# Four layers on one core: sums of code jumps in PSUM, two sets of indicators, quarter splits, and key and value loads on ScalarE's queue

## The chip, the core and the metric

The kernel runs on one core of a Trainium2 chip, as one launch. The core's engines (TensorE or PE, VectorE or DVE, ScalarE or ACT, GpSimd or POOL, and SyncE or SP, which mostly issues DMAs) each work through a list of their own in order and meet only at semaphores. The metric is the device time of the launch in microseconds; the median over the runs counts.

## The reference

x has 8 batches of 128 tokens of 512 features. Four residual layers follow: a linear layer with a per-batch low-rank adapter, a second one of the same kind (adapter scaled by 2), a linear layer whose weight is quantised to a codebook of 8 values, and paged attention with 32 query heads, 8 key heads and head size 128 over 512 cached and 128 new keys.

```python
x = x + (x @ W0.T + b0 + (x @ A0[id].T) @ B0[id].T)
x = x + (x @ W1.T + b1 + 2 * (x @ A1[id]) @ B1[id])
# third layer
lora_delta = lora_B @ lora_A * (32 / 64)
cb = codebook / max(abs(codebook)); scale = exp(scale_log)      # one scale for each row and 128 columns
normalized = (weight + lora_delta) / scale
quantized = cb[searchsorted((cb[:-1] + cb[1:]) * 0.5, normalized, side='left')]
w_eff = (quantized - normalized + normalized) * scale + lora_delta
x = x + x @ w_eff.T
# fourth layer: q, k, v = x @ Wq.T, x @ Wk.T, x @ Wv.T; rmsnorm and rope on q and k;
# pages of the cache gathered by block_table, invalid keys at -1e30, softmax, probs @ v, @ Wo.T
x = x + attention(x)
```

All is float32. The kernel gets there with products in three parts: each operand is split in a high part (rounded to float32r) and a low part (operand minus high), and a product is hi x hi + hi x lo + lo x hi.

## The kernel before

**The front** covers the three linear layers, for 1024 tokens in two halves of 512 (even and odd numbers g: groups 0, 1 are the first layer, 2, 3 the second, 4, 5 the third). A group has four chunks o of 128 output features; `chunk(g, o)` is 12 matmuls of 512 columns into one of six PSUM banks, `hidden(g)` 12 matmuls of the adapter's first factor, `adapter(g, o)` 3 of the second. The identity is added to the weights (`w0_eye`, `w1_eye`), so that the residual comes with the product. After each group ScalarE writes the high part (`rows_high`) and VectorE the low part (`rows_low`) of the new x. Transposes and small products use two banks in turn, `misc_bank` (pq and pkv), in the order of `JOB`.

The weight of the third layer is made beside this, 128 rows k at a time: TensorE's `lora_delta(k)`, ScalarE's `delta_half(k)`, GpSimd's `normalise(k)` and `thresholds(k)`, which writes seven indicators (normalized > threshold) into `over`; VectorE's `sum_jumps(k)` adds the code's jumps times these seven in `code`, `quantised(k)` forms the effective weight in delta, TensorE turns it (`weff(k)`) and ScalarE and VectorE split it (`weff_high`, `weff_low`). `over` has one set, so indicator t of row block k waits until sum t of block k - 1 is done. GpSimd also makes the rotary angles (`angles`) and tables (`rope_tables`), the low part of the second half of x and of w1, and the low part of the first key head's weights in seven pieces (`w0_low`, L338), of which four are needed by the first projection. `normalise(0)` waits for `scale_known`, a reciprocal on VectorE (`scales_known`).

**Attention** goes over 64 units u (8 key heads x 8 batches) in 66 periods j (`PERIODS`), written out by hand for each engine: in period j unit j has its scores and softmax, unit j - 1 its transposed probabilities (ph, pl) and product with the values, unit j - 2 its output product, and unit j + 1 its projections. Each period splits keys and values of a unit: `k_high` and `v_high` on ScalarE, `k_low` and `v_low` on GpSimd, from the single buffers k_raw and v_raw. `v_high(j)` stands near the start of period j on ScalarE, ahead of `o_high(j - 2)`.

**DMA.** SyncE's list has the loads of the front, then 128 page copies (256 KB each, from the cache to kv_batch in HBM, each behind a `value_load` of the page's number): 64 before the first period and the others in periods 0 to 5, 12 in each but the second (`PAGES_BY`). In the loop it issues per period, in this order: v_load(j), k_load(j + 1), mask_load(j + 1), the pages, x_load(j + 3), w_load(j - 1). A key load is 2048 pieces of 128 B, a value load 512 of 512 B. k_load(u) for u < 8 waits for that batch's 16 pages. mask_load(j + 1) waits until VectorE's `mask_max` is done with unit j - 1. ScalarE issues seven loads at the start only. Lines: page copies L50 and L51, keys L56, values L62, x L243, mask L249, w L267.

## Time and profile before

| | |
|---|---|
| median of 3 runs | 1283.62 us (1280.13 to 1283.71) |
| the profiled execution | 1282.66 us, span 1280.8 us |
| PE, DVE, ACT, POOL busy | 94%, 76%, 65%, 47% of the span |
| PE matmuls | 6848, 1207.0 us |
| DMA | 151.87 MB, queue q1 (SyncE's) 41.3% of 16 engines |
| chain that ended last | PE 79%, POOL 9%, SPq 4% |

"Busy" is the share of the span in which an engine runs an instruction that the profile counts; issuing a DMA is not counted and has rows of its own under SPq or ACTq. The shares are means over stages with different limits, so the stage has to be read, not the total. The span is from the first to the last instruction; 1.86 us of the execution lie outside it.

### The profile page before, as it was taken

The numbers are of one execution on the slowest core, as the hardware profiler recorded it, in microseconds if no ns is written. First come the engines' busy times: TensorE is split into PE (matmuls) and PEld (weight loads), VectorE is DVE, ScalarE is ACT, GpSimd is POOL, SyncE is SP. The second block draws the span as 40 slices with busy tenths as digits, with TensorE's granted clock in tenths as the row PEclk, the third lists the DMA queues.
The fourth block names the chain that finished last, engine by engine and source line by source line (L and its number), as shares of the span: only waits on it lengthen the run. The fifth ranks groups of instructions, "written<-read, shape, count | busy, mean of one in ns | idle before, by whom it ended". The sixth has DMA issues, their size and how long they took to land.

```text
span 1280.8 us, 22255 instructions
## 1 busy us (share of the span) xinstructions
PE 1207.0 (94%) x6848; PEld 1043.3 (81%) x6848; DVE 976.6 (76%) x2003; ACT 830.2 (65%) x2251; POOL 596.4 (47%) x669
## 2 busy tenths in 40 slices
PE   6697887879999999999999999999999999999997
PEld 3575776768888888888888888888888888888885
DVE  4686255658888888888888888888888888887775
ACT  3212575557777777777777777777777777776663
POOL 3999633334444444444444444444444444443330
PEclk9888998989999999999999999999999999999998
DMA  7576487773333333333343333333333333332310
GB/s 239 181 243 181 145 232 212 203 199 103 104 103 104 103 96 94 88 87 102 104 103 104 103 98 99 92 87 89 104 103 104 104 104 98 98 87 77 91 50 25
DMA packets 209720, 151.87 MB, mean 119 GB/s; under 512 B 139834, under 2 KB 179003, under 8 KB 207555
## 3 DMA queue, kind: packets, MB, share of 16 engines
q1 hardware_dynamic: 208402, 148.08, 41.3%
q10 hardware_dynamic: 880, 1.32, 0.3%
q8 instruction: 56, 0.92, 0.3%
q0 software_dynamic: 320, 1.05, 0.2%
q14 instruction: 62, 0.50, 0.1%
HBM read 144.11 MB, written 39.86 MB: 144 GB/s over the span
## 4 chain that ended last, share of the span: by engine, by line
PE 79%; POOL 9%; SPq 4%; issue 3%; DMA 2%; DVE 2%; ACT 1%; ACTq 0%; DVEq 0%; POOLq 0%
PE pt L884 10%; PE po L738 6%; PE py L738 5%; PE py L740 5%; PE py L739 5%; PE sc L739 5%; PE sc L738 5%; PE sc L740 5%; PE po L740 5%; PE po L739 5%; PE pq L740 4%; PE pq L738 4%; PE pq L739 4%; POOL over L399 4%; PE pkv L740 2%
## 5 line engine op out<-in xcount | busy, mean ns | idle before, releaser
L501 ACT ACTIVATE ph<-pt 128x512 fp32r<-128x512 f32 x320 | 189.9, 594 | 119.5 <-PE py L740 85.4
L1016 DVE TENSOR_TENSOR pl<-pt,ph 128x512 fp32r<-128x512 f32 x320 | 218.4, 682 | 44.6 <-ACT ph L501 44.3
L1279 DVE SCALAR_TENSOR_TENSOR acc<-po,inv_total,acc 128x512 f32<-128x512 f32 x256 | 191.0, 746 | 8.7 <-PE po L740 6.8
L738 PE MATMUL sc<-kh,qh 128*128 128x320 f32 x512 | 163.7, 320 | 3.5 <-DVE ql L1016 2.3
L406 POOL TENSOR_SCALAR k_mean<-sums 128x1 f32<-128x1 f32 x64 | 12.2, 191 | 322.2 <-ACT squares L577 322.1
L739 PE MATMUL sc<-kl,qh 128*128 128x320 f32 x512 | 158.8, 310 | 0.0
L740 PE MATMUL sc<-kh,ql 128*128 128x320 f32 x512 | 158.3, 309 | 0.0
L1204 DVE CUSTOM_DVE_ANT_0 probs<-sc,mask_u 128x640 f32<-128x640 f32 x128 | 104.7, 818 | 61.4 <-PE sc L740 61.4
L1204 DVE CUSTOM_DVE_ANT_0 w_first<-sc,mask_u 128x640 f32<-128x640 f32 x128 | 104.7, 818 | 55.4 <-PE sc L740 55.4
L738 PE MATMUL po<-w_half,oh 128*128 128x512 f32 x256 | 114.3, 446 | 25.3 <-DVE ol L1016 22.5
L438 POOL TENSOR_TENSOR vl<-v_raw,vh 128x512 fp32r<-128x512 f32 x64 | 83.2, 1300 | 111.7 <-ACT vh L501 111.7
L624 ACT ACTIVATE probs<-probs,shift,q_scale 128x640 f32<-128x640 f32 x128 | 118.1, 923 | 4.2
L624 ACT ACTIVATE w_first<-w_first,shift,q_scale 128x640 f32<-128x640 f32 x128 | 118.1, 923 | 4.3
L427 POOL TENSOR_TENSOR w_first<-w_first 128x512 f32<-128x512 f32 x64 | 82.8, 1293 | 80.0 <-DVE w_first L1220 80.0
L738 PE MATMUL pq<-w_half,x_unit 128*128 128x512 f32 x256 | 112.5, 440 | 0.0
L432 POOL TENSOR_TENSOR kl<-k_raw,kh 128x512 fp32r<-128x512 f32 x64 | 82.8, 1294 | 57.3 <-ACT kh L501 57.3
L738 PE MATMUL py<-ph,vh 128*128 128x512 f32 x256 | 106.5, 416 | 0.0
L738 PEld LDWEIGHTS sc<-kh,qh 128*128 128x128 f32 x512 | 96.5, 189 | 9.0 <-DVE ql L1016 2.5
L740 PE MATMUL pq<-w_half,x_unit 128*128 128x512 f32 x256 | 102.7, 401 | 0.0
L739 PE MATMUL po<-w_half,oh 128*128 128x512 f32 x256 | 101.9, 398 | 0.0
L740 PE MATMUL po<-w_half,ol 128*128 128x512 f32 x256 | 101.9, 398 | 0.0
L739 PE MATMUL pq<-w_half,x_unit 128*128 128x512 f32 x256 | 101.4, 396 | 0.0
(272 smaller groups left out, 3362.5 us busy)
## 6 DMA issues: line engine op xcount, KB each, us to landing
kv_batch<-in_pages SPq DMA_DIRECT2D x128, 256.0 KB, 3.3
x_unit<-x_parts SPq DMA_DIRECT2D x62, 512.0 KB, 3.6
w_raw_u<-in_w_units SPq DMA_DIRECT2D x56, 320.0 KB, 4.2
mask_u<-mask_rows SPq DMA_DIRECT2D x64, 256.0 KB, 3.3
k_raw<-kv_batch SPq DMA_DIRECT2D x64, 256.0 KB, 5.2
v_raw<-kv_batch SPq DMA_DIRECT2D x64, 256.0 KB, 4.7
x_parts<-parts SPq DMA_DIRECT2D x6, 512.0 KB, 5.1
w_first<-in_w_units SPq DMA_DIRECT2D x1, 2560.0 KB, 10.0
```

The lines of the kernel that those rows point to most:

```text
L427: pool.tensor_tensor(qr[:, :, :], q1[:, :, :], q2[:, :, :], ALU.add).then_inc(S["q_roped"], 1)
L432: pool.tensor_tensor(kl[:, u % 2, 0:L], k_raw[:, :], kh[:, u % 2, 0:L], ALU.subtract)\
L438: pool.tensor_tensor(vl[:, u % 2, :, :], v_raw[:, :, :], vh[:, u % 2, :, :], ALU.subtract)\
L501: return act.activation(dst, src, ACT.Copy, **kw)
L624: act.activation(probs[p][:, h, :], probs[p][:, h, :], ACT.Exp, bias=shift[:, p, h:h + 1], scale=q_scale[:, p, h:h + 1], accum_out=total[: ...
L738: pe.matmul(bank, hi, mhi, start=first, stop=False)
L739: pe.matmul(bank, hi, mlo, start=False, stop=False)
L740: return pe.matmul(bank, lo, mhi, start=False, stop=last)
L884: mm = pe.transpose(pt[:, k % 2, h * T:(h + 1) * T], probs[u % 2][:, h, n * P:(n + 1) * P], ident[:, :])
L1016: return dve.tensor_tensor(dst, src, hi, ALU.subtract)
L1204: dve.tensor_tensor_reduce(out=probs[p][:, h, :].rearrange("p (s k) -> p s k", s=2), in0=sc[:, :, 0:KH], in1=mask_u[:, p, :].rearrange("p ...
L1279: dve.scalar_tensor_tensor(out=acc[:, u % B, :], in0=po[:, :], scalar=inv_total[:, u % 2, h:h + 1], in1=acc[:, u % B, :], op0=ALU.mult, op ...
```

## The change

- `code` is no longer a tile in SBUF but the PSUM bank pkv. `misc_bank` is then pq alone; the delta products D1 and D3 use pkv before the first sum, and each other job of `JOBS` waits until the job before it has been taken from the bank.
- `over` has two sets, the second laid over xs (the raw x), used in turn. Indicator t of block k waits for the sum of block k - 2; block 1 waits until xs has been split.
- The splits of the second half of x and of w1 are made in quarters (one of four 128-row blocks at a time), the high part on ScalarE as before and the low part on VectorE instead of GpSimd.
- `k_load` and `v_load` are issued by ScalarE: k_load(0) behind weff_high(3), v_load(0) before k_squares(0), k_load(1) behind q_high(0), and in the loop v_load(j + 1) behind softmax(j, 1) and k_load(j + 2) before softmax(j, 3). SyncE's loop keeps mask, pages, x and w.
- SyncE's first loads have a new order: after x come the page numbers, w2, b0, w1, b1, lens, and last the inputs of the rotary tables. ScalarE loads slog before the lora factors.
- The orders of the four engines in the front are new. GpSimd: scale, adapter rows, normalise 0, 1, thresholds 0, angles, normalise 2, thresholds 1, normalise 3, thresholds 2, 3, tables, w0_low 0 to 6. TensorE: the first chunks of block 0 of x, all four delta products, the other first chunks, then groups 1 to 4 interleaved with hidden, adapter and weff, chunk(5, 0) behind the first projection. VectorE begins with the splits of w0 and x and then makes the adapter rows and the codes; each set's sum stands in two parts (four and three indicators), with rows_low one chunk at a time between. ScalarE's high parts follow the same pattern, with the sines behind rows_high(2, 1) and the pieces of w0_high among the last chunks.

```diff
-            over = sb("over", [P, NCODE - 1, DM])
-            code = sb("code", [P, DM])
+            over = [sb("over", [P, NCODE - 1, DM])]
+            sb("gap0", [P, DM])
...
+        over.append(xs[:, :, :].rearrange("p c t -> p (c t)")[:, 0:(NCODE - 1) * DM]
+                    .rearrange("p (t i) -> p t i", t=NCODE - 1))
...
-        misc_bank = [pq[:, :], pkv[:, :]]
+        misc_bank, code = pq[:, :], pkv[:, :]
...
-            def k_load(u):
-                if there(u):
-                    if u < B:
-                        sp.wait_ge(S[f"pages{u}"], 16 * NPP)
-                    wait(sp, "k_lo", u)
-                    load_keys(sp, u, kv_batch, k_raw).then_inc(S["ld_k"], 16)
-
-            def v_load(u):
-                if there(u):
-                    wait(sp, "v_lo", u)
-                    load_values(sp, u, kv_batch, v_raw).then_inc(S["ld_v"], 16)
...
+            sp.dma_start(page_ids[:, :], table).then_inc(S["ld_table"], 16)
+            sp.dma_start(w2n, w2.rearrange("(k p) i -> p k i", p=P)).then_inc(S["ld_w2"], 16)
+            sp.dma_start(bias[:, 0, :], b0).then_inc(S["ld_bias"], 16)
+            sp.dma_start(w1_raw[:, :, :], w1_t.rearrange("(c p) o -> p c o", p=P)).then_inc(S["ld_w1"], 16)
+            sp.dma_start(bias[:, 1, :], b1).then_inc(S["ld_bias"], 16)
+            sp.dma_start(len_row_i[:, :], lens.rearrange("o b -> b o")).then_inc(S["ld_lens"], 16)
             sp.dma_start(lens_i[:, :], lens.partition_broadcast(P)).then_inc(S["ld_trig"], 16)
             sp.dma_start(invf[:, :], inv_freq.partition_broadcast(P)).then_inc(S["ld_trig"], 16)
-            sp.dma_start(w2n, w2.rearrange("(k p) i -> p k i", p=P)).then_inc(S["ld_w2"], 16)
-            sp.dma_start(bias[:, 0, :], b0).then_inc(S["ld_bias"], 16)
...
-            sp.wait_ge(S["w1_lo"], 1)
+            sp.wait_ge(S["w1_lo"], C)
...
                 if j > 0:
-                    v_load(j)
-                    k_load(j + 1)
                     mask_load(j + 1)
...
+                if k == 1:
+                    pool.wait_ge(S["x_lo"], C)
+                    pool.wait_ge(S["x1_lo"], C)
                 for t in range(NCODE - 1):
-                    wait(pool, "coded", CODED * (k - 1) + t + 1 if k else 0)
-                    pool.tensor_scalar(over[:, t, :], w2n[:, k, :], thr[:, t:t + 1], None, ALU.is_gt)\
+                    wait(pool, "coded", CODED * (k - 2) + t + 1 if k >= 2 else 0)
+                    pool.tensor_scalar(over[k % 2][:, t, :], w2n[:, k, :], thr[:, t:t + 1], None, ALU.is_gt)\
                         .then_inc(S["over_done"], 1)
...
-            pool.wait_ge(S["x1_hi"], 1)
-            minus(parts[:, 1, :, HALF:TOK], xs[:, :, HALF:TOK], parts[:, 0, :, HALF:TOK]).then_inc(S["x1_lo"], 1)
+            scales()
             adapter_rows(1)
-            pool.wait_ge(S["ld_w2"], 16)
-            pool.wait_ge(S["scale_known"], 1)
             normalise(0)
+            normalise(1)
             thresholds(0)
...
-            pool.wait_ge(S["w1_hi"], 1)
-            minus(w1_split[:, 1, :, :], w1_raw[:, :, :], w1_split[:, 0, :, :]).then_inc(S["w1_lo"], 1)
-            normalise(1)
+            angles()
+            normalise(2)
             thresholds(1)
-            normalise(2)
+            normalise(3)
             thresholds(2)
-            pool.wait_ge(S["ld_trig"], 16 * 4)
-            angles()
-            normalise(3)
             thresholds(3)
             rope_tables()
-            w0_low()
-            pool.memset(power[:, :], -0.5).then_inc(S["ready"], 1)
-            pool.wait_ge(S["ready"], 1)
-            pool.memset(mask_u[:, :, L:KEYS], 0.0).then_inc(S["zeroed"], 1)
+            w0_low(0)
...
+            attention_consts()
...
+            def x1_high(c):
+                act.wait_ge(S["ld_x1"], 16)
+                copy(parts[:, 0, c, HALF:TOK], xs[:, c, HALF:TOK]).then_inc(S["x1_hi"], 1)
+
+            def w1_high(c):
+                act.wait_ge(S["w1_eye"], c + 1)
+                copy(w1_split[:, 0, c, :], w1_raw[:, c, :]).then_inc(S["w1_hi"], 1)
...
+            def k_load(u):
+                if there(u):
+                    if u < B:
+                        act.wait_ge(S[f"pages{u}"], 16 * NPP)
+                    wait(act, "k_lo", u)
+                    load_keys(act, u, kv_batch, k_raw).then_inc(S["ld_k"], 16)
+
+            def v_load(u):
+                if there(u):
+                    wait(act, "v_lo", u)
+                    load_values(act, u, kv_batch, v_raw).then_inc(S["ld_v"], 16)
+
+            def first_keys():
+
+                act.wait_ge(S["weff_done"], C)
+                act.wait_ge(S["mask_sent"], 16)
+                k_load(0)
+
...
                 softmax(j, 1)
+                v_load(j + 1)
...
+                k_load(j + 2)
                 softmax(j, 3)
...
+                if name in ("D1", "D3"):
+                    wait(pe, "delta_done", m - 1)
+                    return code
+                if m > 0:
+                    pe.wait_ge(S[taken(JOBS[m - 1])[0]], taken(JOBS[m - 1])[1])
...
+            def first_chunks(c):
+                pe.wait_ge(S["x_lo"], c + 1)
+                pe.wait_ge(S["wl_lo"], c + 1)
+                for o in range(C):
+                    base(0, o, c)
...
+            def x1_low(c):
+                dve.wait_ge(S["x1_hi"], c + 1)
+                low(parts[:, 1, c, HALF:TOK], xs[:, c, HALF:TOK], parts[:, 0, c, HALF:TOK]).then_inc(S["x1_lo"], 1)
+
+            def w1_low(c):
+                dve.wait_ge(S["w1_hi"], c + 1)
+                low(w1_split[:, 1, c, :], w1_raw[:, c, :], w1_split[:, 0, c, :]).then_inc(S["w1_lo"], 1)
...
-            def sum_jumps(k):
+            def rows_low(g, o):
+                dve.wait_ge(S["xh_new"], 4 * g + o + 1)
+                dve.scalar_tensor_tensor(out=parts[:, 1, o, half(g)], in0=chunk_bank[(4 * g + o) % 6],
+                                         scalar=bias[:, g // 2, o:o + 1], in1=parts[:, 0, o, half(g)],
+                                         op0=ALU.add, op1=ALU.subtract).then_inc(S["xl_new"], 1)
+
+            def sum_jumps(k, first, last):
                 n, done = (NCODE - 1) * k, CODED * k
-                dve.wait_ge(S["over_done"], n + 1)
-                wait(dve, "weff_done", k)
-                dve.tensor_scalar(code[:, :], over[:, 0, :], jump[:, 0:1], cb[:, 0:1], ALU.mult, ALU.add)\
-                    .then_inc(S["coded"], 1)
-                for t in range(1, NCODE - 1):
+                if first == 0:
+                    if k == 0:
+                        dve.wait_ge(S["delta_done"], C)
+                    wait(dve, "weff_done", k)
+                    dve.wait_ge(S["over_done"], n + 1)
+                    dve.tensor_scalar(code, over[k % 2][:, 0, :], jump[:, 0:1], cb[:, 0:1], ALU.mult, ALU.add)\
+                        .then_inc(S["coded"], 1)
+                for t in range(max(first, 1), last):
                     dve.wait_ge(S["over_done"], n + t + 1)
                     dve.wait_ge(S["coded"], done + t)
-                    dve.scalar_tensor_tensor(out=code[:, :], in0=over[:, t, :], scalar=jump[:, t:t + 1], in1=code[:, :],
+                    dve.scalar_tensor_tensor(out=code, in0=over[k % 2][:, t, :], scalar=jump[:, t:t + 1], in1=code,
                                              op0=ALU.mult, op1=ALU.add).then_inc(S["coded"], 1)
 
             def quantised(k):
                 done = CODED * k
                 for step, op in ((NCODE - 1, ALU.subtract), (NCODE, ALU.add)):
                     dve.wait_ge(S["coded"], done + step)
-                    dve.tensor_tensor(code[:, :], code[:, :], w2n[:, k, :], op).then_inc(S["coded"], 1)
-                dve.wait_ge(S["coded"], done + CODED)
+                    dve.tensor_tensor(code, code, w2n[:, k, :], op).then_inc(S["coded"], 1)
+
+            def scaled(k):
+                dve.wait_ge(S["coded"], CODED * (k + 1))
...
+            x1_low(1)
+            x1_low(2)
             x_low(2)
+            x1_low(3)
+            scales_known()
             x_low(3)
+            mask_values()
+            w1_eye(0)
+            adapter_a_low(0)
```

## Rows read from the trace of the kernel before

**Rows 1.** Windows: span, busy PE, PEld, DVE, ACT, POOL (count), clock, DMA share, GB/s.
```profile
231.00:253.00 22.00, 18.43 (x104) 15.93 (x103) 13.48 (x30) 12.35 (x34) 7.61 (x9) 0.92 0.68 199
253.00:276.00 23.00, 18.95 (x105) 16.44 (x105) 13.57 (x30) 12.36 (x34) 7.62 (x9) 0.93 0.81 222
297.00:314.00 17.00, 17.00 (x104) 14.98 (x103) 14.10 (x30) 12.25 (x34) 7.68 (x9) 1.00 0.37 98
```

**Rows 2.** Chain of waits, 0 to 320 us: start, duration, what.
```profile
29.07 4.56 POOL parts L338
...
36.35 1.31 POOL acc L390
...
39.30 12.22 POOL over L399 x7
51.52 4.46 POOL w_split L338
...
117.83 12.01 POOL tabs L383 x16
129.84 12.05 POOL w_half L338 x7
...
142.66 0.59 POOL k_rstd L409
```

**Rows 3.** The tile v_raw, 150 to 300 us: waits until (us, times), landing times.
```profile
  DMA v_raw<-kv_batch: 24.2, 6
...
DMA to landing us min/median/max: 4.7/5.9/7.2
```

**Rows 4.** Timeline of SyncE's queue in the ramp: start, duration, line, transfer.
```profile
255.03 0.46 SPq L56 DMA_DIRECT2D k_raw<-kv_batch  x1
255.54 4.46 SPq L249 DMA_DIRECT2D mask_u<-mask_rows  x1
260.75 14.27 SPq L51 DMA_DIRECT2D kv_batch<-in_pages  x12
275.13 0.51 SPq L243 DMA_DIRECT2D x_unit<-x_parts  x1
275.69 0.43 SPq L267 DMA_DIRECT2D w_raw_u<-in_w_units  x1
```

**Rows 5.** Timelines of both DMA-issuing queues at the start of the run.
```profile
3.14 1.79 SPq L275 DMA_DIRECT2D xs<-in_x_t  x2
...
3.27 1.54 ACTq L653 DMA_DIRECT2D lbt<-in_lora_b_t  x1
```

**Rows 6.** Timeline of ScalarE in a steady period; in brackets the idle time before.
```profile
618.41 0.28 ACT L577 ACTIVATE squares<-pkv 128x128 bf16<-128x128 f32 x1 [0.91 <-PE pkv L740]
...
624.06 0.62 ACT L501 ACTIVATE kh<-k_raw 128x512 fp32r<-128x512 f32 x1
...
626.61 0.60 ACT L501 ACTIVATE ph<-pt 128x512 fp32r<-128x512 f32 x1 [0.70 <-PE py L740]
```

**Rows 7.** Timeline of SyncE's queue in the steady part.
```profile
608.98 0.33 SPq L243 DMA_DIRECT2D x_unit<-x_parts  x1
...
625.86 0.33 SPq L243 DMA_DIRECT2D x_unit<-x_parts  x1
```

**Rows 8.** The tile over: durations in ns (min/median/max) of its instructions.
```profile
L399 POOL TENSOR_SCALAR over<-acc,thr x28: 1555/1568/2082, 39.3 to 114.6; 128x512 f32<-128x512 f32 x28
L1150 DVE SCALAR_TENSOR_TENSOR code<-over,jump,code x24: 750/994/4976, 45.0 to 116.2; 128x512 f32<-128x512 f32 x24
```

**Rows 9.** Timeline of VectorE in the front.
```profile
23.86 0.25 DVE L1087 RECIPROCAL rscale<-scale 128x16 f32<-128x16 f32 x1
29.53 4.65 DVE L1016 TENSOR_TENSOR bl<-acc,bh 128x512 fp32r<-128x512 f32 x1 [5.41 <-ACT bh L501]
...
75.14 0.74 DVE L1137 SCALAR_TENSOR_TENSOR parts<-py,bias,parts 128x512 fp32r<-128x512 f32 x1
```

**Rows 10.** Window with the tile pt alone: one chunk of 12 matmuls.
```profile
135.00:137.90 2.90, 2.88 (x12) 2.06 (x11) 0.00 (x0) 0.00 (x0) 1.00 0.19 75
```

More of the change, by code:

```diff
@@ L928, in _ @@
+            first_chunks(2)
+            first_chunks(3)
             adapters(0)
-            pe.wait_ge(S["x1_lo"], 1)
             chunk(1, 0)
             hidden(0)
+            hidden(1)
+            adapter(0, 0)
+            adapter(0, 1)
+            adapter(0, 2)
+            adapter(0, 3)
+            adapters(1)
             chunk(1, 1)
-            for o in range(C):
-                adapter(0, o)
-            hidden(1)
             chunk(1, 2)
-            adapters(1)
+            chunk(1, 3)
@@ L958, in _ @@
-            pe.wait_ge(S["xl_new"], 12)
-            for o in range(C):
-                if o >= 2:
-                    weff(o)
-                pe.wait_ge(S["weff_lo"], o + 1)
-                chunk(4, o)
-            pe.wait_ge(S["xl_new"], 16)
-            chunk(5, 0)
+            hidden(2)
+            chunk(2, 0)
+            chunk(2, 1)
+            adapter(2, 0)
+            adapter(2, 1)
+            chunk(2, 2)
+            hidden(3)
+            chunk(2, 3)
+            weff(0)
+            adapter(2, 2)
```

382 lines of the change are left out of this document (233 added, 149 removed).

## The prediction, made before the changed kernel ran

> **What bounds the kernel now.** I read the windows first, then the chain of waits, then the DMA queue and one steady period. The windows split the run in three. From about 297 us on, TensorE is busy without a gap (17.00 of 17.00 us) and the DMA engines are at 0.37; between about 190 and 297 us TensorE leaves a sixth of its time idle and the DMA engines are at 0.68 to 0.81 [rows 1]. Before 150 us comes the front, three linear layers and a table, with one unit of attention not yet begun.
>
> In the front the chain of waits is GpSimd's. It begins its first long subtraction at 29.07, normalises the first row of w2 at 36.35, and from there has no gap until the first key's inverse root at 142.66 [rows 2]: 106.3 us. Its pieces are four sets of seven indicators, one split of w1 (4.46), the angles, the tables (12.01) and the seven low halves of the first weights (12.05).
>
> In the second stretch, which I call the ramp, ScalarE waits for v_raw: 24.2 us in six waits, with 5.9 us from issue to landing [rows 3]. The DMA queue of SyncE shows why. One lap of it has no idle time: values, keys (255.03), mask (255.54, and this issue lasts 4.46 us), 12 page copies in 14.27, x_unit at 275.13, the weights at 275.69, and only then the next value load [rows 4]. So a lap is some 21.6 us where TensorE needs 16.9: in the steady part x_unit is issued every 16.88 us [rows 7]. In those steady periods SyncE has room and TensorE sets the pace.
>
> **Front, the start.** GpSimd loses the split of the second half of x (4.56) and the wait that stood before it, and the split of w1 (4.46) [rows 2]. VectorE takes both, in quarters. What now starts normalise(0) is scales_known, which stands on VectorE behind the table of codes and behind the quarters of x. In the trace the table is done and the reciprocal starts at 23.86 [rows 9]; the four splits of x and w0 ahead of it come earlier now, since ScalarE no longer stands behind the delta products between them, but x1_low(3) waits for x1_high(3) behind delta_half(3), and so for four lora products and the first 12 matmuls. I put normalise(0) at 25.0. It would be 29 if ScalarE reached the second half of x no sooner than now [rows 2], and some 3 us before 23.86 if the table came sooner and the quarters of x cost nothing (an estimate; w2 must have landed too). I take the value near the 23.86 row, as the same small operations lead to it. Gain here: 36.35 - 25.0 = 11.3 us.
>
> **Front, the rest of GpSimd.** Of the 106.3 us, 4.46 go with w1. The indicator sets: 28 instructions, median 1568 ns, up to 2082; VectorE's sums over them run 750 to 4976 ns [rows 8]. The spread is contention: a VectorE operation with both inputs in SBUF stood 4.65 us while GpSimd's 4.56 us subtraction ran, and one with an input in PSUM took 0.74 beside a running indicator [rows 9]. The first set took 12.22 [rows 2] against 7 x 1.555 = 10.9 undisturbed. With the sums in PSUM this meeting is gone in three sets (the last ran clean), up to 3.8 us; the quarters of w1 and the hidden and adapter splits still meet GpSimd. The bounds are 0 and 3.8, I take 2.5. GpSimd's remaining list is then 106.3 - 4.46 - 2.5 = 99.3 us, and the inverse root comes at 25.0 + 99.3 = 124.3 instead of 142.66: 18.3 us earlier.
>
> The Trainium skill states the port rule in "SBUF — State Buffer", section on contention: the pair of ports that VectorE and GpSimd share is locked for a whole instruction. By that rule the quarters on VectorE, two inputs in SBUF each, can also hold GpSimd up; if all eight did for their 0.68 us, 5 us of the gain would be lost.
>
> **Does anything else in the front come later than GpSimd?** Two sets of indicators and the angles between them take away GpSimd's waits for VectorE. By the list above the last indicator is out at about 97. Behind it stand the rest of the sum, quantised and scaled (about 4.5 us), four transposes, a copy and a low half (2), one chunk of 12 matmuls at 2.88 [rows 10] and the first splits of x (1): about 109. The linear chain itself, hidden and chunk products of 2.88 us each in the new order, comes to chunk(4,1) at about 103 if each waits for the rows that it names. The first projection needs w0_lo(4), which GpSimd gives at about 118. So some 8 us of slack cover the TensorE order, the single misc bank and the quarter splits; these I cost at nothing, and beyond 8 us of lateness they cost one for one. SyncE's pages of the first four batches start 10 us earlier (the table of pages is now the sixth load instead of the last), so they end about 109 as well, before they are needed.
>
> **The ramp.** Keys and values leave SyncE's queue. What stays of a lap: 15.0 for the pages with their address loads, x_unit 0.57, weights 0.5, mask 0.45 if it no longer stands behind the keys' descriptors, together 16.5 against a period of 16.88 [rows 4, 7]. ScalarE issues v_load(j+1) in mid-period, right ahead of the ph copy of [rows 6] and more than half a period before vh needs it, with 5.9 to land [rows 3]: the 24.2 us of waits go. Next in line is the DMA work: 0.68 x 22 and 0.81 x 23 are 33.6 us for two laps [rows 1], 16.8 a lap, so at a pace of 16.9 the 16 engines are nearly full and landings grow. k_load(j+2) is issued at about 616.3 in the steady part (before the last softmax, 1.2 us long, that ends 0.91 ahead of 618.41) for a kh copy at 624.06, so 7.7 us ahead, where it had 13.8 (1.3 us behind x_unit at 608.98) [rows 6, 7]; and k_load(7) needs the last page, issued about when ScalarE gets there. I charge 4.6 us for both, about 0.7 in each of five laps and 1 for the last page; bounds 0 and 15 (below). Ramp: 24.2 - 4.6 = 19.6 us.
>
> **Steady part.** ScalarE now issues two DMAs in each period. Their durations on SyncE are 0.42 to 0.46 [rows 4]. The value load stands before the ph copy that had 0.70 us of idle time; the key load before the last softmax of the unit, behind which ScalarE idles 0.91 [rows 6]. Both fit. Cost 0; bounds 0 and 0.9 a period. The end of the kernel is untouched.
>
> Sum, against the profiled execution (1282.66, span 1280.8): 1282.66 - 18.3 - 19.6 = 1244.8. That execution lies 0.96 below the median, within the spread of the runs; I forecast 1245.
>
> **Rivals.**
> (a) The keys' descriptors hold SyncE back whoever issues them. For: the mask behind the keys lasts 4.46, and at the start of the run SyncE's and ScalarE's issues stall together, 3.14 + 1.79 = 4.93 and 3.27 + 1.54 = 4.81 [rows 4, 5]. Against: each had six or seven issues of its own out by then, so each may be held by its own queue. Then a lap stays 16.5 + 4.0 = 20.5 in four laps, SyncE falls 4 x 3.6 = 14.5 us behind, and k_load(7) on ScalarE waits for the last page by that much. Ramp gain 19.6 - 14.5 + 3 (no DMA crowding) = 8.1; time 1256. The Trainium skill says in "Perfetto Trace Analysis", section on hardware DMA instructions, that the descriptor generator is shared and locked by one sequencer at a time; the trace can't tell this from (a)'s other reading.
> (b) The new order is late somewhere in the front: VectorE has 8 more splits (5.4 us) and each of its waits now stands before rows that TensorE needs. If the first projection comes at 127 instead of 118, the front gives 9 and the time is 1254.
> (c) Slower: the two issues land on ScalarE's path in each period, and with them the ph copies that feed TensorE. All 0.94 us in 58 undisturbed periods are 54 us: 1245 + 54 = 1299. From 38.6 / 58 = 0.67 us a period it is a loss. For: ScalarE is 12.25 of 17 us busy [rows 1] and gives TensorE its operands. Against: the gaps in [rows 6].
> (d) Nothing: the gains are eaten, 1280 to 1287.
>
> **Numbers.** Forecast 0.60, own range 1237 to 1252; still better than that 0.06; (a) 0.15; (b) 0.10; (c) 0.07; (d) 0.02. Range 1236 to 1258. What 0.3% (about 4 us) can tell: faster 0.91, same 0.02, slower 0.07.
>
> **What would show it.** The inverse root of the first key (POOL k_rstd) near 124; indicator sets of 10.9 to 11.5 us; normalise(0) at 25; the linear chain ready before the fourth low half of the weights. In the ramp: no wait of ScalarE for v_raw, mask issues of 0.4 instead of 4.5 to 5.3, periods of 17 to 18 us. In (a) the page or mask issues right behind ScalarE's key load are long. In the steady part x_unit every 16.88 us; at 17.2 or more (c) is at work. The forecast is wrong if steady periods lengthen, or if GpSimd shows new waits between 25 and 124.

## The result, and the profile after

The changed kernel takes 1231.6 us (median of 4 runs, 1229.29 to 1231.94) against 1283.7 (4 runs, 1280.13 to 1286.77): ratio 0.959, 95% interval 0.956 to 0.962. It gains 52 us where 39 were forecast, and the time lies below the range of 1236 to 1258. The profiled execution has 1231.31 us and a span of 1229.6.

Page of the kernel after: parts 1, 3 and 4, cut.

```profile
PE 1192.1 (97%) x6848; PEld 1034.5 (84%) x6848; DVE 969.8 (79%) x2011; ACT 831.8 (68%) x2257; POOL 581.5 (47%) x667
...
q1 hardware_dynamic: 42514, 114.52, 28.9%
q10 hardware_dynamic: 166768, 34.88, 13.7%
...
PE 90%; POOL 5%; DVE 2%; ACT 1%; issue 1%; DMA 1%; ACTq 0%; DVEq 0%; POOLq 0%
```

TensorE's share of the chain went from 79 to 90%, GpSimd's from 9 to 5, and SyncE's queue (SPq, 4% before) is no longer in it. Most packets now belong to q10, ScalarE's queue, although it carries 35 of 152 MB: the keys and values are the small pieces.

A good way to split a gain is to take one marker that both kernels have and subtract its start times. I took k_rstd(0), the first inverse root of a key, and the first, eighth and last of the 64 reciprocals inv_total, one per unit:

| stretch of the span | before | after | change | forecast |
|---|---|---|---|---|
| start to k_rstd(0) | 142.66 | 118.35 | -24.3 | -18.3 |
| k_rstd(0) to the first reciprocal | 28.30 | 29.35 | +1.05 | 0 |
| ramp, seven intervals | 143.2 | 118.5 | -24.7 | -19.6 |
| next 55 intervals | 928.7 | 928.4 | -0.3 | 0 |
| last interval | 15.0 | 12.4 | -2.6 | 0 |
| after the last reciprocal | 22.9 | 22.6 | -0.3 | 0 |
| span | 1280.8 | 1229.6 | -51.2 | -37.9 |

**The front.** Chain of waits and GpSimd's timeline of the kernel after, from which the terms of [rows 2] can be read again (start, duration, what; in the timeline also line and operands).

```profile
18.09 0.69 DVE parts L1114
...
18.96 1.31 POOL acc L348
...
20.57 1.44 POOL acc L350
...
22.10 1.55 POOL acc L389
```

```profile
28.52 11.53 POOL L403 TENSOR_SCALAR over<-acc,thr 128x512 f32<-128x512 f32 x7
...
57.86 10.82 POOL L403 TENSOR_SCALAR xs<-acc,thr 128x512 f32<-128x512 f32 x7
...
71.56 11.13 POOL L403 TENSOR_SCALAR over<-acc,thr 128x512 f32<-128x512 f32 x7
82.67 10.79 POOL L403 TENSOR_SCALAR xs<-acc,thr 128x512 f32<-128x512 f32 x7
...
105.67 11.91 POOL L326 TENSOR_TENSOR w_half<-w_first,w_half 128x768 fp32r<-128x768 f32 x7
...
118.35 0.58 POOL L419 TENSOR_TENSOR k_rstd<-k_mean,power 128x1 f32<-128x1 f32 x1
```

VectorE's timeline just before the first normalise step:

```profile
18.09 3.70 DVE L1114 TENSOR_TENSOR parts<-xs,parts 128x512 fp32r<-128x512 f32 x6
21.71 0.25 DVE L1185 RECIPROCAL rscale<-scale 128x16 f32<-128x16 f32 x1
```

The first normalise step starts at 22.10 (36.35 in [rows 2]); VectorE's reciprocal ends at 21.96 and GpSimd's own gathers of the adapter rows at 22.01, so the two inputs come almost together. From there GpSimd has no gap, as before, and its list lasts 96.25 us (106.3 before). The two names, over and xs, are the two sets. With the first projection TensorE still waits for GpSimd. The chain shows it idle from 107.42 to 112.88 without naming what ends the wait; by the program it is w0_lo(4), the fourth low part of the first weights.

```profile
107.42 5.45 issue
112.88 0.55 PE pkv L813
```

The sums that read the sets, by tile (ns, min/median/max), beside [rows 8], where one had a median of 994 and a maximum of 4976:

```profile
L1258 DVE SCALAR_TENSOR_TENSOR pkv<-over,jump,pkv x12: 747/756/757, 32.2 to 82.7; 128x512 f32<-128x512 f32 x12
```

**The ramp.** SyncE's queue in one lap, the kernel after, to be laid beside [rows 4]:

```profile
212.44 0.42 SPq L254 DMA_DIRECT2D mask_u<-mask_rows  x1
213.62 14.34 SPq L51 DMA_DIRECT2D kv_batch<-in_pages  x12
228.06 0.52 SPq L248 DMA_DIRECT2D x_unit<-x_parts  x1
228.63 0.42 SPq L260 DMA_DIRECT2D w_raw_u<-in_w_units  x1
```

The mask's issue lasts 0.42 us instead of 4.46, and pages, x, weights and mask need 15.7 us of a lap of 16.8 (mask to mask, 212.44 to the next at 229.21). The windows of the ramp, the kernel after (columns as in [rows 1]):

```profile
198.00:215.00 17.00, 17.00 (x103) 14.96 (x102) 14.09 (x30) 12.34 (x35) 7.66 (x9) 1.00 0.87 276
215.00:232.00 17.00, 17.00 (x103) 14.98 (x102) 14.10 (x30) 11.32 (x34) 7.63 (x9) 1.00 0.92 290
...
231.00:253.00 22.00, 22.00 (x136) 19.57 (x135) 17.43 (x39) 15.27 (x43) 8.99 (x12) 1.00 0.51 134
```

TensorE is busy without a gap, at the full clock (granted 0.92 and 0.93 in [rows 1]), in the first two windows with the DMA engines at 0.87 and 0.92. The tile v_raw, 125 to 250 us, beside [rows 3]: the line of waits for the DMA is gone, and the landings have become shorter.

```profile
  ACT vh L505: 6.0, 5
...
DMA to landing us min/median/max: 3.4/4.2/5.3
```

The keys do wait a little now. Below, a key load on ScalarE's queue, and ScalarE's waits for the keys from 100 to 300 us (engine, tile, line, releaser, sum in us, times, longest):

```profile
213.54 0.37 ACTq L56 DMA_DIRECT2D k_raw<-kv_batch  x1
ACT kh L505 <- DMA k_raw<-kv_batch: 2.8, 2, 1.6
```

The load of 213.54 is also the test of rival (a): SyncE issues pages right behind it, from 213.62 on, and they take 14.34 us for twelve, much as in the kernel before (14.27 in [rows 4]); none of the 128 page issues of this kernel lasts over 0.75 us.

### The profile page after: what moved, and what is told of

Read it like the earlier page. It is cut to its first block, busy times and chain, and to the rows that moved or that the text cites. A ratio compares the mean times of both kernels' runs of the same rounds, so it can differ in the third digit from the quotient of the medians.

```text
span 1229.6 us, 22271 instructions
## 1 busy us (share of the span) xinstructions
PE 1192.1 (97%) x6848; PEld 1034.5 (84%) x6848; DVE 969.8 (79%) x2011; ACT 831.8 (68%) x2257; POOL 581.5 (47%) x667
## 3 DMA queue, kind: packets, MB, share of 16 engines
q0 software_dynamic: 320, 1.05, 0.2%
## 4 chain that ended last, share of the span: by engine, by line
PE 90%; POOL 5%; DVE 2%; ACT 1%; issue 1%; DMA 1%; ACTq 0%; DVEq 0%; POOLq 0%
PE pt L979 11%; PE sc L813 6%; PE sc L814 6%; PE sc L815 6%; PE py L813 6%; PE py L815 6%; PE py L814 6%; PE po L813 6%; PE po L815 5%; PE po L814 5%; PE pq L815 5%; PE pq L813 5%; PE pq L814 5%; PE pkv L813 2%; PE pkv L815 2%; PE pkv L814 2%
## 5 line engine op out<-in xcount | busy, mean ns | idle before, releaser
L813 PE MATMUL pq<-w_half,x_unit 128*128 128x512 f32 x256 | 111.9, 437 | 0.0
L815 PE MATMUL pq<-w_half,x_unit 128*128 128x512 f32 x256 | 101.9, 398 | 0.0
L814 PEld LDWEIGHTS sc<-kl,qh 128*128 128x128 f32 x512 | 96.6, 189 | 5.5
```

What stands on the lines that cost most here:

```text
L813: pe.matmul(bank, hi, mhi, start=first, stop=False)
L814: pe.matmul(bank, hi, mlo, start=False, stop=False)
L815: return pe.matmul(bank, lo, mhi, start=False, stop=last)
```

## The experiments

Each kernel was timed in three or more rounds beside the kernel before on the same chip; the kernel before had medians of 1281.3 to 1285.8 us in these sets, so differences under some 2 us between sets are not read. A profile has a scatter of its own: experiments 5 and 8 leave the code of the ramp as it is in the kernel after, apart from a wait in the front, and their ramps last 116.9 to 119.7 us beside its 118.5, the fifth interval 17.8 to 19.9 beside its 17.7.

**1. The kernel after, with keys and values back on SyncE.**

```diff
-            v_load(0)                  # ScalarE's list, also k_load(0), k_load(1)
-                v_load(j + 1)          # and k_load(j + 2)
+                    v_load(j)          # SyncE's list, ahead of mask_load(j + 1)
+                    k_load(j + 1)
```

> The kernel after, with the loads of keys and values back on SyncE at their old places. My theory: the queue part alone is worth 24.5 us in the ramp (the seven intervals of inv_total shrank from 143.2 to 118.7 us) and 3.1 us at the end, and the rest of the gain is the front's 23.3 us. So this kernel should take 1231.6 + 27.6 = about 1259 us, with k_rstd(0) still at about 118.4 us, ramp intervals of 22 to 25 us again, mask issues of 4 to 5.4 us behind the keys, and the last interval 15.0 us. The rival on record, that the descriptors hold SyncE whoever issues, would leave it at 1232; a front that feeds part of the ramp's gain (the earlier start meets other transfers) would put it 3 us or more to either side of 1259.

Measured: 1258.6 us (1258.1 to 1264.1). k_rstd(0) at 119.4, ramp intervals 16.9, 17.4, 25.4, 21.0, 23.7, 21.5, 16.9 (142.7 us), last interval 14.9. So the queue part is worth 27.0 us in the kernel after, 24.2 of them in the ramp and 2.5 in the last interval, and the rival of the shared generator would have left this kernel where the kernel after is.

**2. The kernel before, with both loads on ScalarE.**

```diff
-                    v_load(j)          # SyncE's list
-                    k_load(j + 1)
+                v_load(j + 1)          # ScalarE's list, behind softmax(j, 1)
+                k_load(j + 2)          # before softmax(j, 3)
```

> The kernel before, with the loads of keys and values alone moved to ScalarE, at the places that the change gives them. If front and queue add up: 1283.7 - 27.6 = about 1256 us, k_rstd(0) at 142.7 us as before, ramp intervals near 17 us, masks issued in 0.3 to 0.5 us. If my forecast's 19.6 us for this part were its real worth and the rest came from the front, about 1264 us. If the place of the first loads matters (they now wait for the last high part of the folded weight), score(0) is late by the wait and the time is 2 us or more above 1256.

Measured: 1254.2 us (1253.4 to 1256.8), k_rstd(0) at 142.46, ramp 117.1 us, last interval 12.4. The queue part alone gives 29.1 us, and adding the front to it another 22.6; from the other side the front gives 24.7 and the queue 27.0. The two parts add up to within 2 us. Here too the windows of the ramp have PE 22.00 of 22.00 us, now at the place where [rows 1] has 18.43:

```profile
231.00:253.00 22.00, 22.00 (x133) 19.40 (x133) 18.62 (x40) 15.94 (x49) 10.39 (x13) 1.00 0.89 279
```

**3. The keys alone, and the values alone, on ScalarE.** The first kernel is the kernel before with only k_load moved as in experiment 2 (v_load, which stays, then holds the wait for the unit's pages itself), the second with only v_load moved.

> The kernel before, with the keys alone on ScalarE and the values left on SyncE at their place behind the store (they now wait themselves for the unit's pages to be written, as the keys' load did ahead of them). With the values alone on ScalarE the gain was 15.3 us (1268.0 us), with both 29.2 us (1254.2 us). Theory A: it is the number of 4 us stalls per lap of SyncE's list that counts; each of the two loads makes one, so keys alone give 14 to 15 us as well (about 1268.5 us), with the stall now on the instruction behind the values. Theory B: what counts is the keys' stall alone, and moving the keys gives 20 us or more (1263 us or less). The end's 3 us stay in this kernel in both, since the values still stand behind a store.

> The kernel before, with the values alone on ScalarE and the keys left on SyncE. ScalarE no longer waits for the values (24.2 us of waits in six laps before), but the pages and the mask still stand behind the keys on SyncE: a lap of SyncE's list in the ramp holds 14.3 us for the pages, 4.5 us for the mask and 2 us for the rest, 20.8 us. If that list bounds a lap, the waits move to the keys or the next x and the intervals stay at 20 to 21 us: a gain of 5 to 9 us, about 1276 us. If only the place of the values' issue at the end of that list was at fault, the intervals fall to 17 us and the time to about 1259 us.

Measured: keys alone 1262.7 us (1259.7 to 1264.1), a gain of 23.1 against the runs beside it; values alone 1268.0 (1264.9 to 1269.8), a gain of 15.3. The keys' gain is what theory B of the first text says (20 us or more), and the values' result lies between the two of the second text. The sum of both, 38.4, exceeds the 29.1 that they give together, so each takes away something of the same list. SyncE's queue shows what is different about the keys. With the values on ScalarE (first fence) the mask behind the keys still takes 5.27 us; with the keys on ScalarE (second fence) the mask behind the values takes 0.53:

```profile
249.31 0.39 SPq L56 DMA_DIRECT2D k_raw<-kv_batch  x1
249.75 5.27 SPq L249 DMA_DIRECT2D mask_u<-mask_rows  x1
255.78 14.23 SPq L51 DMA_DIRECT2D kv_batch<-in_pages  x12
```

```profile
237.20 0.38 SPq L62 DMA_DIRECT2D v_raw<-kv_batch  x1
237.64 0.53 SPq L249 DMA_DIRECT2D mask_u<-mask_rows  x1
238.92 14.52 SPq L51 DMA_DIRECT2D kv_batch<-in_pages  x12
```

Both loads carry 256 KB, but the keys make 2048 packets and the values 512: ScalarE's queue counts 132976 packets with the keys alone in it and 34672 with the values alone, 880 of them from the start's loads. So the stall goes with the many small packets and not with the load or its bytes; number and size of the packets change together here and are not told apart. Theory A (one stall per load) is refuted, and so is B's claim that the keys' stall alone counts. That the values alone still gain 15.3 us I read so: on SyncE they stand at the end of a lap that is 22 us long and are used at once; issued half a period ahead by ScalarE they are there in time until SyncE's list falls a whole period behind, and the intervals are 16.9, 22.3, 24.5 and 18.2 in laps 3 to 6 instead of 24.7, 21.8, 22.6 and 21.7. Of the last interval's 2.6 us, the values have all (12.4 with the values moved, 14.9 with the keys alone).

**4. The sums back in SBUF.** The kernel after with a tile in SBUF for the running sum; the delta products keep their two banks.

```diff
-        misc_bank, code = pq[:, :], pkv[:, :]
+        misc_bank, d_bank, code = pq[:, :], pkv[:, :], code_tile[:, :]   # code_tile lies in SBUF
```

> The kernel after, with the running sum of code values (code) in SBUF as before, so that VectorE's two adapter sums per code read and write SBUF while GpSimd makes the indicators. Theory: the sums in PSUM are what took GpSimd's indicator sets from 12.2 and 12.5 us to 11.5 and 11.1 us (3.05 us in the whole list from the normalise step on), because the sums in SBUF stretch (0.99 us median, up to 4.98 us in the kernel before, 0.75 us after). Then k_rstd(0) comes 2.5 to 4 us later and the time is 1234 to 1236 us. Rival: the sets became faster for another reason (two sets, so that no multiplication waits on a sum), and this kernel is at 1231.6 us within 0.5.

Measured: 1238.7 us (1235.7 to 1240.3); k_rstd(0) at 125.22, 6.9 us later. The mechanism is right, and its size is about twice what I expected (2.5 to 4 us). VectorE's sums by tile:

```profile
L1258 DVE SCALAR_TENSOR_TENSOR gap<-over,jump,gap x12: 739/1172/1346, 32.1 to 86.3; 128x512 f32<-128x512 f32 x12
L1258 DVE SCALAR_TENSOR_TENSOR gap<-xs,jump,gap x12: 743/994/1770, 64.3 to 98.7; 128x512 f32<-128x512 f32 x12
```

GpSimd's list from the normalise step (22.32) is 102.9 us instead of 96.25. Only 2.5 of the 6.65 lie in the four sets (46.77 against 44.27 us). The rest is in GpSimd's other work beside VectorE's sums, quantised() and the scaling of code, which use the tile too: the angles take 1.9 us more (16.8 for 14.9), the tables 1.1 (single ones 1.19 for 0.74), the normalise steps 0.7 and nws 0.5 (1.09 for 0.54).

```profile
86.23 12.48 POOL L403 TENSOR_SCALAR xs<-acc,thr 128x512 f32<-128x512 f32 x7
98.79 1.09 POOL L369 TENSOR_SCALAR nws<-nw 128x128 f32<-128x128 f32 x1
...
101.74 1.19 POOL L374 TENSOR_TENSOR tabs<-cosv,nw 128x256 f32<-128x256 f32 x1
```

**5. One set of indicators.**

```diff
-        over.append(xs[...])                          # the second set
+        over.append(over[0])
-  wait(pool, "coded", CODED * (k - 2) + t + 1 if k >= 2 else 0)
+  wait(pool, "coded", CODED * (k - 1) + t + 1 if k >= 1 else 0)
```

> The kernel after, with one set of indicators instead of two: each indicator of chunk k then waits until VectorE has added the one of chunk k-1. Theory: GpSimd makes a set in about 11 us and VectorE adds it in 15 x 0.75 = 11.3 us, close behind it; the first indicator of a set would wait only where VectorE is late (its sums share VectorE with quarter splits and the fold). I expect waits of 1 to 5 us in all on GpSimd, and 1232.5 to 1237 us. Rival: the sums run so close behind that a second set is worth nothing, 1231.6 us within 0.5.

Measured: 1231.9 us (1229.4 to 1233.5), k_rstd(0) at 118.12, and no wait of GpSimd for a sum between 22 and 118 us. The rival holds: at 0.76 us a sum and 1.56 an indicator, VectorE is always through with a set before GpSimd comes back to it. The second set is worth nothing in this kernel.

**6. The quarter splits back on GpSimd.**

```diff
-            x1_low(c)        # VectorE, c = 0..3, likewise w1_low(c)
+  minus(parts[:, 1, c, HALF:TOK], ...)                # GpSimd, ahead of normalise(0)
+  minus(w1_split[:, 1, c, :], ...)                    # GpSimd, behind thresholds(0)
```

> The kernel after, with the low parts of the second tokens and of the second layer's weights back on GpSimd (four subtractions of 0.6 to 1.0 us ahead of the normalise step, four of about 1.1 us in its list), VectorE without them. Theory: GpSimd's list from the normalise step to the last table is the front's chain without a gap, so all that is put into it is paid: about 8 to 9 us, k_rstd(0) at 126 to 127 us, time about 1240 us. Rival: the 5.45 us for which TensorE stands idle before project_kv(0) and the start's slack hide part of it: 1234 us or less.

Measured: 1244.4 us (1242.7 to 1245.9), k_rstd(0) at 130.96, 12.6 later. GpSimd's list is the front's chain, and more is paid than the instructions: the x quarters put off the normalise step by 4.4 us (26.51), and the w1 quarters take 9.9, as GpSimd waits there for ScalarE's high parts:

```profile
43.85 2.53 POOL L326 TENSOR_TENSOR w_split<-w_raw,w_split 128x512 fp32r<-128x512 f32 x2
50.36 1.50 POOL L326 TENSOR_TENSOR w_split<-w_raw,w_split 128x512 fp32r<-128x512 f32 x1 [3.98 <-ACT w_split L511]
52.52 1.29 POOL L326 TENSOR_TENSOR w_split<-w_raw,w_split 128x512 fp32r<-128x512 f32 x1 [0.66 <-ACT w_split L511]
```

The sum of the two is 14.3; 1.7 us of it come back, 1.1 of them in the angles behind, which run less disturbed (13.8 instead of 14.9). Of the front's 24.7 us, the sums in PSUM (experiment 4, 7.1) and the quarters on VectorE (12.8) make 19.9 if they add up; no run takes back the rest of the front alone, the new orders and the first loads.

**7. The store behind the loads.** The kernel before; on SyncE the store of a finished block moves from ahead of v_load(j) to behind mask_load(j + 1).

> The kernel before, with the store of a finished block moved on SyncE from ahead of the values' load to behind the mask's load. Theory: the last lap's 2.6 us (15.0 against 12.4 us between the last two inverses) and the 0.5 us around it came from the store that stands in front of the values' load, which waits for its block and so holds the values back. This kernel should take 1280.5 us (3 us less), the ramp and k_rstd(0) unchanged. Rival: those 3 us come from keys and values in one queue with the stores, whichever stands first: 1283.6 us.

Measured: 1279.9 us (10 runs, 1276.1 to 1282.3) against 1284.2 (13 runs), ratio 0.9969, interval 0.9954 to 0.9984, so 2 to 6 us. The last interval is 12.4 instead of 15.0 us, ramp (143.0) and front (142.65) are unchanged. SyncE's timeline near the end, first the kernel before, then this one:

```profile
1242.85 0.35 SPq L272 DMA_DIRECT2D out_x<-acc  x1
1243.24 0.43 SPq L62 DMA_DIRECT2D v_raw<-kv_batch  x1
```

```profile
1230.17 0.37 SPq L62 DMA_DIRECT2D v_raw<-kv_batch  x1
1242.57 12.74 SPq L272 DMA_DIRECT2D out_x<-acc  x2
```

The last values' load was issued 13 us late in the kernel before, because the store in front of it waited for its block. The change mends this by the way, as it takes the values out of that queue.

**8. More issues on ScalarE.** The kernel after with two more small loads in each period from the ninth unit on, and then with one, right behind the keys.

```diff
+                spare_load(j)          # 128x16, nobody reads it
                 v_load(j + 1)
...
+                spare_load(j)
                 k_load(j + 2)
```

> The kernel after, with two more small loads (128x16, into a tile that nothing reads) issued by ScalarE in each period from the ninth unit on, one ahead of the values' load and one ahead of the keys' load. Theory: an issue costs ScalarE 0.37 to 0.39 us and is covered by its 32% of idle time, so TensorE's period stays 16.87 us and the time within 1 us of 1231.6. Rival: ScalarE's list is close enough to TensorE's that 0.75 us a period more is partly paid: 0.2 to 0.75 us x 56 periods, 11 to 42 us more (1243 to 1274 us).

```diff
                 k_load(j + 2)
+                spare_load(j)
```

> The kernel after, with one more small load (128x16, into a tile that nothing reads) issued by ScalarE right behind the keys' load in each period from the ninth unit on. In the kernel before the mask's issue of SyncE took 4.5 to 5.4 us behind the keys' load of 2048 pieces, after 0.32 to 0.53 us with the keys in another queue. Theory: it is the queue's own room that the keys fill, so the next issue in the same queue stands 4 us, now on ScalarE, with the fourth head's softmax behind it; that delays TensorE by 1 to 4 us in each of 56 periods: 1290 to 1450 us. If the stall is there but the softmax has 4 us of slack, the issue shows 4 us and the time stays below 1240. Rival: the stall in the kernel before came from the pages' packets in front of the keys (in the ramp alone), and this issue takes 0.4 us: 1231.6 us within 1.

Measured: 1230.7 us (1229.6 to 1231.7) with the two ahead, and 1236.6 (1234.9 to 1237.8) with the one behind. The same small issue, by its tile (ns, min/median/max), ahead and behind:

```profile
L606 ACTq DMA_DIRECT2D spare<-in_w_units x112: 334/352/353, 272.3 to 1203.9; - x112
```

```profile
L606 ACTq DMA_DIRECT2D spare<-in_w_units x56: 352/1654/3307, 281.1 to 1210.6; - x56
```

Two issues more, 0.7 us a period, cost nothing, so rival (c) of the forecast was far from deciding. Behind the keys the issue takes 1.65 us in the median, with no pages near and on the other engine: the stall stays in the queue that the 2048 packets are in. The 4 us that I expected are the ramp's, where 12 pages stood ahead of the keys too; that the pages make the difference is my reading, no run takes them away alone. And ScalarE covers most of it: its waits there add up to 93.6 us, 1.7 in each (below, from the engine's list of waits), of which 5 reach the end; so the time is that of the case that I had put below 1240 us, with a shorter stall than its 4 us.

```profile
ACT shift L508 <- issue: 93.6, 54, 3.2
```

**9. More bytes in the ramp.** The kernel after with one more copy in each of the first seven units, from the weights to DRAM that nothing reads.

```diff
+                spare_copy(j)          # w_units[0:2], or [0:4]
                 v_load(j + 1)
```

> The kernel after, with one more copy of 640 KB (two weight pieces of 128x640, from DRAM into DRAM that nothing reads) issued by ScalarE ahead of the values' load in each of the first seven units. The windows of the ramp show a DMA share of 0.83 to 0.92 at 255 to 290 GB/s. Theory A (my forecast's charge): at that share the engines are full, 640 KB at 290 GB/s are 2.2 us, and they are paid in the four laps that still copy pages: 4 to 10 us more (1236 to 1242 us), with waits for values or keys. Theory B: loads are issued so far ahead that later landings reach nobody; the share rises towards 1.0 and the ramp's seven intervals stay at 118.5 us: 1231.6 us within 1.5.

> The same with 1280 KB a copy (four weight pieces). At 290 GB/s these are 4.4 us a lap on top of laps that are 0.83 to 0.92 full of 16.9 us, so 1.7 to 3 us a lap more than the engines hold. Theory A: 10 to 25 us more (1242 to 1257 us). Theory B: the queues run behind by 7 to 12 us over four laps and catch up where the pages end (share 0.5 and less from 232 us on), and only the last pages and the loads behind them are late: 0 to 5 us more.

Measured: 1232.4 us (1231.9 to 1234.7) with 640 KB, 1242.8 (1241.0 to 1244.7) with 1280 KB. Windows of the first, then of the second:

```profile
181.00:198.00 17.00, 17.00 (x102) 14.95 (x101) 14.09 (x30) 12.42 (x35) 7.67 (x9) 1.00 0.97 315
...
215.00:232.00 17.00, 15.22 (x94) 13.23 (x93) 11.62 (x25) 10.07 (x30) 7.10 (x8) 1.00 0.90 303
```

```profile
181.00:198.00 17.00, 13.59 (x71) 11.70 (x70) 8.88 (x20) 8.84 (x24) 5.64 (x6) 0.90 0.95 314
```

At a share of 0.97 TensorE still has no gap. With 640 KB ScalarE's waits for keys go from 2.8 to 6.3 us, it still has none for values, the fifth interval is 20.1 us and the ramp 120.9; experiment 8 has a fifth interval of 19.9 without any copy, so little or nothing of this can be put down to the bytes. With 1280 KB the ramp is 128.8 us and ScalarE waits 11.6 us for values; the 11.2 us more are theory A at its lower end. So for 640 KB theory B holds and for 1280 KB A: there was room for something like 0.6 MB a lap, and the change's own ramp was inside it.

**10. Versions meant to be faster.** In the first, GpSimd makes the tables of units 0 and 1, then the first four low parts of the weights, tables 2 to 4, the first inverse root, and tables 5 to 7; the low parts 4 to 6 follow v_low(0). ScalarE's w0_high(2) and (3) come ahead of weff_high(3).

```diff
-  rope_tables(); w0_low(0) ... w0_low(6); attention_consts(); normal(0)
+  rope_tables(0, 2); w0_low(0) ... w0_low(3); rope_tables(2, 5)
+  attention_consts(); normal(0); rope_tables(5, B)     # w0_low(4..6) behind v_low(0)
```

> A version meant to beat the kernel after: GpSimd makes the tables of units 0 and 1 first, then the low parts of the first four weight pieces, then tables 2 to 4, then the first scale; tables 5 to 7 follow it, and the low parts of the last three pieces come inside the first unit's work, where only the second unit's scores need them. So 3 x 1.46 + 3 x 1.8 = 9.8 us leave GpSimd's list ahead of k_rstd(0), minus a step that comes earlier than its input can: the normalised weights' high parts are due at 102 to 109 us. I expect k_rstd(0) at 110 to 112 us and 1222 to 1226 us. Rival: the linear layers end at 107.4 us and project_kv(0) at 112.9 us, so the other chain is the bound at once, and the work moved behind costs the first periods what it saved: 1229 to 1233 us.

Measured: 1224.2 us (1223.8 to 1224.7), ratio to the kernel before 0.954 (0.952 to 0.956); k_rstd(0) at 111.74. It beats both kernels, by 7 us the one after. The chain shows why it stops there: x_first_low now hands over to the first projection with 0.05 us between them, so it is the linear layers and no longer the tail of GpSimd's list that end last.

```profile
107.82 0.39 ACT x_unit L515
108.23 0.43 DVE x_unit L1124
108.71 0.39 PE pkv L823
```

The second adds an earlier start to it:

```diff
-            adapter_rows(0); scales()       # GpSimd
+            scales(); adapter_rows(0)
-            scales_known()                  # VectorE, behind the quarters of x
+            scales_known()                  # right behind codes()
```

> The kernel of the later tables (1224.2 us), and in it the scales made on GpSimd ahead of the adapter rows, and their reciprocal on VectorE right behind the table of codes instead of behind the quarters of x. Theory: the front's chain in that kernel is still GpSimd's up to the last indicator, so what the normalise step gains (22.1 to about 20 us) comes through: 1222 to 1222.5 us. Rival: the adapter rows come later by the 3 us of the scales, the second token half's adapter products with them, and nothing is gained or 1 us is lost: 1224 to 1225.5 us.

Measured: 1223.5 us (1221.2 to 1225.9), ratio 0.955 (0.954 to 0.957). In its trace the normalise step starts at 18.62 (23.17 in the first version), the first projection at 105.88 (108.71) and k_rstd(0) at 108.92, 2.8 us earlier, more than expected: the linear layers wait for the codes, and so for GpSimd's indicators. But its ramp is 118.5 us where the first version's profiled run has 117.1, and the two times can't be told apart. Whether the 2.8 us are kept stays open.

## Why the prediction was wrong, step by step

**The start.** Mis-sized: 11.3 us were forecast, 14.25 came. I put the normalise step at 25.0, by the reciprocal at 23.86 [rows 9]. The reciprocal came at 21.71: the table of codes was done at 18.09, 5.8 us before the row that I went by, since the splits of x and w0 ahead of it no longer wait between each other for ScalarE and TensorE, and from 18.09 VectorE ran six quarters without a gap. I had taken the earlier table for the case at the edge. GpSimd's second gather of adapter rows, which I had not named, ended 0.05 us behind the reciprocal. 2.9 us of the miss.

**GpSimd's list.** 99.3 us were forecast, 96.25 came. My term for the indicator sets was right in size: 2.5 forecast, 2.6 measured (46.9 to 44.3). The mis-sized step is that I let the relief stop there. The sums, quantised() and the scalings of delta work on code as well and used to meet the normalise steps (0.9 us less now), the angles (0.5), nws (0.6), the tables (0.9) and the low parts (0.1): 3.0 us together. That all of it goes back to code is shown only from the other side, by experiment 4: code in SBUF costs 6.65 us of the list. Against the 5.6 that the list really lost (2.6 and 3.0), about 1 us is then left for what the quarters on VectorE and the rest of the new order cost GpSimd, and experiment 6 finds 1.1 of it in the angles. The Trainium skill ("SBUF — State Buffer", the section on contention) has VectorE and GpSimd share a pair of ports under an exclusive lock, by which my forecast feared 5 us from the quarters. The traces agree that operations with their operands in SBUF stretch each other, and that a sum with the running value in PSUM doesn't (757 ns at most); but the quarters met little, at about 1 us.

**The slack behind the fourth low part.** Right in kind: the splits behind chunk(4, 3) end at 107.42, forecast 109, and TensorE then waits 5.45 us for w0_lo(4), forecast 8. Rival (b) did not happen. 1.05 us were given back between k_rstd(0) and the first reciprocal. Experiment 1 has k_rstd(0) 1.05 us later than the kernel after (119.40 for 118.35) and the first reciprocal at the same time (147.72 for 147.70), so this last microsecond of the earlier k_rstd(0) reaches nobody; what paces the reciprocal there is not settled.

**The ramp.** The wait for the values, 24.2 us [rows 3], went as forecast, and the masks take 0.42. The failed term is the charge of 4.6 us for full DMA engines, keys issued 7.7 us ahead and the last page. The arithmetic was right, 16.8 us of DMA work a lap and a measured share of 0.83 to 0.92; the conclusion wasn't. The values' loads, issued 10 to 12 us ahead of their use, had no wait, and their landings even became shorter (5.9 to 4.2 us in the ramp; why is not shown). What the charge was meant for did occur at the keys and the last page: key loads took up to 10.0 us to land, ScalarE waited 2.8 us for keys in two laps and 1.0 for a page. But it cost 0.8 us in the fifth interval (17.7), and the sixth was 16.1, so that the two together last two periods and nothing is left of it. Experiment 9 shows where the charge begins: 640 KB more leave the time within what can be read (0.8 us), 1280 KB cost 10.3 us of the ramp. Besides, the two windows of [rows 1] granted a clock of 0.92 and 0.93 to a TensorE that stood waiting; after, it is 1.00 in both. 5.1 us of the miss.

**Rival (a), the shared generator.** Refuted, by SyncE's page issues right behind ScalarE's key loads (twelve in 14.34 us, none over 0.75) and by experiments 1 and 8. The short masks (0.42) don't show it by themselves, as they are issued 1.1 to 1.5 us ahead of ScalarE's key loads. The Trainium skill ("Perfetto Trace Analysis", the section on hardware DMA instructions) has each such instruction lock a generator that sequencers share; whatever lock there is, the mask's 4.46 us of [rows 4] are not it, as the stall stays with the queue.

**The steady part.** Right: periods of 16.87 us, as before; experiment 8 puts rival (c) out of reach.

**"The end of the kernel is untouched."** Wrong, 2.9 us of the miss. I had looked at the steady order of SyncE's list and not at its last laps, where a store that waits for a finished block stands ahead of the values' load. Experiment 7 shows it by itself.

In sum: 6.0 us in the front less 1.05 given back, 5.1 in the ramp, 0.3 in the steady part and 2.9 at the end make the 13.3 by which the span's change exceeds my sum. All misses but one have the same sign. In GpSimd's list and at the end I priced the thing that the edit names, and not the other work that had been suffering from the same cause; at the start I held on to an old row, and in the ramp I charged for a delay that later laps made up.

## What to carry to other kernels

When an edit takes away a contention or a queue stall, list all the work that met it, not only the work that the edit is about, and walk the moved load's queue through its last laps as well as its steady ones. A DMA share of 0.9 is no bound by itself: ask how far ahead of its use each load is issued, charge only those that are used within a landing time, and ask whether the next lap makes the delay up. Put a load of many small packets in a queue in which nothing urgent stands behind it.

## What the hardware showed that I had not expected

- An issue behind a load of 2048 packets in the same queue took 4.5 to 5.3 us in the ramp ([rows 4], experiment 3) and 1.65 us in the median in steady periods; behind one of 512 packets with the same bytes 0.53. In the other queue, the page issues that began 0.08 us behind such a load took as long as before, twelve in 14.34 us.
- The DMA engines moved 315 GB/s at a share of 0.97 with TensorE still at 17.00 of 17.00 us (experiment 9).
- VectorE's sums with their running sum in PSUM stay at 747 to 757 ns beside GpSimd's indicators, and with it in SBUF at 739 to 1770.
